# Matmuls on the weights during the gather and in two stops of the first chunks, and the first chunk's columns of the parts by themselves

## The diff under test

While the first tile's gathers are issued, TensorE runs three matmuls on the layer-2 weights after each gather from the eighth on; it is told of each by a semaphore that the gather's issue raises. Seven more such matmuls stand in iteration -1 and five in iteration 0, behind the first selection (`make_y(1, 0)`). Their output goes to a buffer that is started anew afterwards. The first quarter of the parts is made in two pieces: the 4 columns of the first chunk, then, behind ScalarE's work of iteration -1, the other 12; `neg1` of the first tile comes after these.

```diff
@@ -99,6 +99,8 @@
 LAST_PIECE = next(n for n, piece, *_ in MLP if piece == 2)
 
 EARLY = (2, 4)
+WARM_FROM, WARM = 8, 3
+FILL = {-1: 7, 0: 5}
 
 
 def dlrm_tower(nc, dense, ids, tables, W_top1, b_top1, W_top2, b_top2, W_top3,
@@ -201,6 +203,8 @@
         s_add1 = sem("s_add1")
         s_add2 = sem("s_add2")
         s_first = sem("s_first")
+        s_head = sem("s_head")
+        s_issued = sem("s_issued")
         s_parts = sem("s_parts")
         s_tp = sem("s_tp")
         s_stack = sem("s_stack")
@@ -285,10 +289,11 @@
 
         @block.gpsimd
         def _(pool):
-            def gather(f, to=land):
+            def gather(f, to=land, issued=None):
                 nc.gpsimd.indirect_dma_start(
                     to[:, f, 0:D], None, tables[f],
-                    bass.IndirectOffsetOnAxis(idxs[:, f:f + 1].bitcast(U32), 0)).then_inc(s_gath, 16)
+                    bass.IndirectOffsetOnAxis(idxs[:, f:f + 1].bitcast(U32), 0),
+                    engine_sem=issued).then_inc(s_gath, 16)
 
             def next_rows(t):
                 pool.wait_ge(s_gath, t * (16 * FIELDS))
@@ -343,7 +348,7 @@
             nc.gpsimd.tensor_copy(idxs[:, :], idx[:, 0, :]).then_inc(s_idxs, 1)
             pool.wait_ge(s_idxs, 1)
             for f in range(FIELDS):
-                gather(f, to=emb)
+                gather(f, emb, s_issued)
             next_rows(1)
             for f in range(0, 8):
                 gather(f)
@@ -392,6 +397,11 @@
                 nc.scalar.activation(to[:, m, 0:hi - lo], mlp_bank(n)[:, 0:hi - lo], ACT.Relu,
                                      bias=bias[:, m:m + 1]).then_inc(s_act, 1)
 
+        def spin(times):
+
+            for _ in range(times):
+                nc.tensor.matmul(acc2[:, 1, :], w2h[:, 0, :], flat(w2h)[:, 0:N], start=True, stop=True)
+
         def pe_iteration(pe, c, g, t):
             parity = g % 2
             here, before = acc2[:, parity, :], acc2[:, 1 - parity, :]
@@ -450,7 +460,10 @@
                 chunk = (g + 1) % PER_TILE
                 if chunk % (PER_TILE // QUARTERS) == 0:
                     later = 1 if g + 1 >= PER_TILE else 0
-                    pe.wait_ge(s_parts, QUARTERS * (t + later) + chunk // (PER_TILE // QUARTERS) + 1)
+                    if c >= 0:
+                        pe.wait_ge(s_parts, QUARTERS * (t + later) + chunk // (PER_TILE // QUARTERS) + 1)
+                if c == -1:
+                    pe.wait_ge(s_head, 1)
                 if live(c):
                     pe.wait_ge(s_x, 2 * c + 2)
                     pe.wait_ge(s_z1, c + 1)
@@ -468,6 +481,7 @@
                 if live(c - 1):
                     pe.wait_ge(s_whole, c)
                 make_y(1, 0)
+                spin(FILL.get(c, 0))
             if live(c - 1):
                 use_round(c - 1, E)
                 use_round(c - 1, B)
@@ -511,6 +525,10 @@
             pe.wait_ge(s_w1, 1)
             pe.wait_ge(s_w2, 6)
             pe.wait_ge(s_cast, 2)
+
+            for f in range(WARM_FROM, FIELDS):
+                pe.wait_ge(s_issued, f)
+                spin(WARM)
             for c in range(-1, PER_TILE):
                 pe_iteration(pe, c, c, 0)
             for t in range(1, TILES - 1):
@@ -601,9 +619,6 @@
                 round_part(c, Z)
                 round_part(c, Y)
                 round_part(c, X)
-            if g == -1:
-                for half in range(2):
-                    negate(act, neg1, 0, s_neg1, s_emb, half)
             if isinstance(c, int) and c in (CHUNKS - 1, CHUNKS):
                 for n in range(EARLY[0]) if c == CHUNKS - 1 else range(*EARLY):
                     act_dense(act, n)
@@ -615,12 +630,18 @@
             nc.scalar.copy(sel[:, :, :], sel32[:, :, :]).then_inc(s_cast, 1)
             act.wait_ge(s_gath, 16 * FIELDS)
             first = [emb_top[:, :, 0:QD]] + [top(rest, FIELDS) for rest in head_rest]
-            for k in range(PARTS):
-                if k:
-                    act.wait_ge(s_first, k)
-                done = nc.scalar.copy(parts[:, 0:QD, k, :], first[k].rearrange("p f d -> p d f"))
-            done.then_inc(s_parts, 1)
-            for c in range(-1, PER_TILE):
+
+            for n, d in enumerate((slice(0, DD), slice(DD, QD))):
+                for k in range(PARTS):
+                    if k:
+                        act.wait_ge(s_first, 2 * n + k)
+                    done = nc.scalar.copy(parts[:, d, k, :], first[k][:, :, d].rearrange("p f d -> p d f"))
+                done.then_inc(s_parts if n else s_head, 1)
+                if n == 0:
+                    act_iteration(act, -1, -1, 0)
+            for half in range(2):
+                negate(act, neg1, 0, s_neg1, s_emb, half)
+            for c in range(PER_TILE):
                 act_iteration(act, c, c, 0)
             for t in range(1, TILES - 1):
                 for g in range(PER_TILE):
@@ -735,9 +756,11 @@
             dve.wait_ge(s_cast, 2)
             dve.wait_ge(s_w2, 6)
             dve.wait_ge(s_gath, 16 * FIELDS)
-            nc.vector.tensor_tensor(head_rest[0], emb[:, :, 0:QD], emb_top[:, :, 0:QD], ALU.subtract).then_inc(s_first, 1)
-            dve.wait_ge(s_first, 1)
-            nc.vector.tensor_tensor(head_rest[1], head_rest[0], top(head_rest[0], FIELDS), ALU.subtract).then_inc(s_first, 1)
+            for n, d in enumerate((slice(0, DD), slice(DD, QD))):
+                nc.vector.tensor_tensor(head_rest[0][:, :, d], emb[:, :, d], emb_top[:, :, d], ALU.subtract).then_inc(s_first, 1)
+                dve.wait_ge(s_first, 2 * n + 1)
+                nc.vector.tensor_tensor(head_rest[1][:, :, d], head_rest[0][:, :, d], top(head_rest[0], FIELDS)[:, :, d],
+                                        ALU.subtract).then_inc(s_first, 1)
             for c in range(-1, PER_TILE):
                 dve_iteration(dve, c, c, 0)
             for t in range(1, TILES - 1):
```

## The program it belongs to

```python
e = jnp.stack([tbl_0[ids[:, 0]], ..., tbl_31[ids[:, 31]]], axis=1)      # (1024, 32, 64)
def _cin_layer(h, h0, W, b):
    Wr = W.reshape(W.shape[0], Hn, Mn)
    x = jnp.einsum('bhd,bmd,ohm->bod', h, h0, Wr) + b[None, :, None]
    return jax.nn.relu(x)
x1 = _cin_layer(h0, h0, W1, b1)
next_hidden, direct1 = x1[:, :64], x1[:, 64:]
direct2 = _cin_layer(next_hidden, h0, W2, b2)
z = jnp.sum(jnp.concatenate([direct1, direct2], axis=1), axis=-1)
h = jnp.concatenate([z, dense_ctx], axis=1)
h = jnp.maximum(h @ W_top1 + b_top1, 0.0)
h = jnp.maximum(h @ W_top2 + b_top2, 0.0)
y = h @ W_top3
```

## Where the time went without the edit

| what | value |
|---|---|
| time, median of 3 runs (lowest to highest) | 2203.86 us (2203.41 to 2206.22) |
| the profiled execution: its time, its span | 2205.06 us, 2203.3 us |
| busy share of the span: PE, DVE, POOL, ACT | 97%, 86%, 85%, 72% |
| share of PE in the chain that ended last | 95% |
| PE busy in the stretch 1000 to 1100 us | 98.09 us |
| PE busy in the stretch 0 to 40 us | 0.00 us |
| first and last gather of the first tile issued at | 3.68 us and about 43.5 us, one each 1.25 us |

### Profiler output for the unedited kernel

How to read it: one execution, slowest core, us unless ns; L and a number is a source line. 1 busy time by engine, 2 the same in 40 slices (tenths; PEclk the granted TensorE clock), 3 DMA queues, 4 the chain that set the end, 5 groups by cost and what they waited for, 6 DMA issues and landing times.

```text
span 2203.3 us, 24806 instructions
## 1 busy us (share of the span) xinstructions
PE 2137.9 (97%) x8428; PEld 1436.0 (65%) x8428; DVE 1888.2 (86%) x1950; ACT 1586.0 (72%) x1816; POOL 1875.6 (85%) x1052
## 2 busy tenths in 40 slices
PE   0999999999999999999999999999999999999999
PEld 0566666666666666666666666666666666666665
DVE  2889899889998899888898889988898888998882
ACT  1776777777776777767777777777777778777663
POOL 7888898898998899888898889889898887777772
PEclk9999999999999999999999999999999999999999
DMA  3667767677666776677766686677776676666662
GB/s 80 161 148 168 182 150 154 144 187 168 150 150 151 181 169 150 148 164 167 165 151 147 167 189 143 150 155 175 169 160 145 149 184 162 146 142 144 151 140 55
DMA packets 113200, 339.33 MB, mean 154 GB/s; under 512 B 22641, under 2 KB 23409, under 8 KB 110130
## 3 DMA queue, kind: packets, MB, share of 16 engines
q0 software_dynamic: 47360, 226.53, 51.4%
q1 hardware_dynamic: 65714, 111.22, 15.7%
HBM read 11.56 MB, written 0.00 MB: 5 GB/s over the span
## 4 chain that ended last, share of the span: by engine, by line
PE 95%; POOL 1%; DMA 1%; DVE 1%; issue 1%; ACT 1%; SPq 0%
PE misc L405 20%; PE acc L414 20%; PE acc L422 20%; PE acc L415 20%; PE ybank L400 5%; PE acc L480 5%; POOL emb L289 1%; PE misc L466 1%; PE misc L488 1%; PE misc L458 1%; PE ybank L380 1%; DMA xr<-xr 1%; DVE raw L643 1%; PE misc L380 0%; ACT xr L563 0%
## 5 line engine op out<-in xcount | busy, mean ns | idle before, releaser
L313 POOL TENSOR_TENSOR low<-raw,high 128x1024 fp32r<-128x1024 f32 (+1 forms) x512 | 1424.2, 2785 | 149.1 <-PE acc L422 114.9
L558 ACT CAST high<-raw 128x1024 fp32r<-128x1024 f32 (+1 forms) x512 | 565.4, 1152 | 311.9 <-DVE raw L643 307.1
L643 DVE TENSOR_TENSOR raw<-ybank,xr 128x1024 f32<-128x1024 f32 (+1 forms) x512 | 671.9, 1353 | 21.1 <-DMA xr<-xr 9.5
L414 PE MATMUL acc<-high,w2h 128*128 128x512 f32 x1152 | 516.4, 448 | 0.0
L405 PE MATMUL misc<-whole,w1t 128*128 128x512 f32 x1024 | 484.0, 595 | 0.0
L643 DVE TENSOR_TENSOR sums<-ybank,xr 128x1536 f32<-128x1536 f32 x256 | 447.4, 1748 | 9.5 <-DMA minus<-sums 8.3
L415 PE MATMUL acc<-high,w2l 128*128 128x512 f32 x1152 | 454.3, 394 | 0.0
L556 ACT ACTIVATE minus<-sums 128x1536 fp32r<-128x1536 f32 x256 | 381.4, 1490 | 3.6 <-PE acc L422 0.5
L647 DVE TENSOR_TENSOR whole<-ybank,bsb 128x512 f32<-128x512 f32 x512 | 328.7, 683 | 54.3 <-ACT bsb L576 51.4
L422 PE MATMUL acc<-low,w2h 128*128 128x512 f32 x1152 | 354.9, 416 | 0.0
L307 POOL DMA_DIRECT2D minus<-sums x256 | 281.8, 1101 | 77.7 <-PE acc L415 66.4
(11 more groups left out here) (75 smaller groups left out, 1852.5 us busy)
## 6 DMA issues: line engine op xcount, KB each, us to landing
minus<-sums POOLq DMA_DIRECT2D x256, 768.0 KB, 6.8
xr<-xr SPq DMA_DIRECT2D x128, 224.0 KB
xr<-xr SPq DMA_DIRECT2D x128, 192.0 KB
xr<-xr SPq DMA_DIRECT2D x128, 160.0 KB, 2.5
emb<-neg POOLq DMA_DIRECT2D x16, 1024.0 KB, 6.8
xr<-xr SPq DMA_DIRECT2D x128, 96.0 KB, 2.4
xr<-xr SPq DMA_DIRECT2D x128, 64.0 KB
emb<-land SPq DMA_DIRECT2D x7, 1024.0 KB, 4.6
```

Source lines behind the costliest of these rows:

```text
L313: nc.gpsimd.tensor_tensor(rest_of(k), product_of(k), round_of(k).bitcast(F32), ALU.subtract)\
L414: nc.tensor.matmul(psum, weights[:, w, :], round_of(k)[:, i, :], start=first and i == 0, stop=False)
L558: nc.scalar.copy(round_of(k), product_of(k)).then_inc(s_round[k], 1)
L643: nc.vector.tensor_tensor(product_of(k), y, x, ALU.mult).then_inc(s_product[k], 1)
```

## Expected

TensorE sets the pace from about 80 us, and the head's serial chain decides when chunks 0 and 1 start. Savings of 1.7, 1.8 and 1.0 us sum to 4.5, giving 2199.4 us, range 2195.8 to 2202.6.

## On the chip

About level: a run takes 0.31% more time than it did.

The changed kernel took 2211.45 us (median; 2209.45 to 2214.17), the kernel before, run beside it, 2204.21 us: ratio 1.0031, 95% interval 1.0020 to 1.0042. It is slower by about 7 us. The profiled execution took 2211.19 us, its span was 2209.4 us (before 2205.06 and 2203.3).

What follows compares the result with a forecast made beforehand.

Steps and rivals of the forecast that it cites:

- The sum: Head before the full stream: parts 1.7, clock in chunk -1 1.8, clock in chunk 0 1.0; 4.5 us saved in all.
- Each microsecond taken off [the head] should shift the full stream after it.: Head's serial chain up to chunk 0 and chunk 1: time saved there moves the stream equally, if GpSimd can follow.
- The sum's first two terms: Head: 1.7 us from shorter copies of the parts; 1.8 us in chunk -1 from faster matmuls, shorter transposes and selections.
- GpSimd as the limit: Head: GpSimd's DMA for A and first long subtraction can come about 2 to 3 us earlier, so most savings survive.
- A held clock worth 1.0 us in chunk 0: Chunk 0's six layer-1 matmuls: a held clock gives up to 1.9 us, half counted because TensorE mostly waits for products.
- The rival: the semaphores on the gathers: Head's 32 gathers: 0.3 us more each adds 9.6 us, giving about 2209; chance of slower 0.06.

## Review

### Why the prediction was wrong

It forecast 2199.4 us, 4.5 us faster; the time was 2211.45 us. The sum counted only the shortening of the head (all that runs ahead of the full stream). It gave the extra matmuls a cost of nothing outside the head, and so left out what decided: their instructions move the places in the stream where TensorE's instruction packets are fetched.

**Main cause.** The 84 filling matmuls and their 84 weight loads shift TensorE's instruction stream by 168 instructions, and with it the 16,384-byte packets that fetch it, by 1.26 chunks. Two DMAs of 1 MB per tile add to the rows. The rotation of `xr` that follows each (six DMAs of SyncE whose copies VectorE's products need) is delayed by them already: in the kernel before, the first product that needs it starts 5.15 to 5.80 us after the rotation's first issue in 12 of 14 cases, where 5.06 is the undisturbed value (the other two: 6.43, and 6.64 with a packet in it). Where a packet falls into such a rotation in the changed kernel it is 6.6 to 7.0 us, VectorE's products come late, and TensorE, which has no slack, waits. Before, one of these 14 rotations had a packet in its first 5 us; after, four. With 44 discarded short matmuls more, which bring the shift to 256 instructions, one whole packet, the same changed kernel took 2204.24 us instead of 2211.45 (the kernel before beside it: 2204.87). That is the number that shows it. The counter-test, the kernel before with 168 discarded instructions and nothing else changed, rose from 2204.87 to 2208.40 us. When the two adding DMAs of each later tile were issued 3.4 and 4.3 us earlier, the changed kernel took 2202.84 and the kernel before 2202.49 us: with the adding DMAs further ahead there is hardly a difference.

The Trainium skill, "Runtime: NRT & Kernel Launch", section "Instruction fetch mechanics", says that an engine's instruction memory is refilled in 16 KiB blocks of 256 instructions over a DMA queue of the sequencer's own, and that the cost is mostly hidden. The traces agree on the block (16,384 bytes; with 256 instructions more, the packets came back to their places to 0.01 chunk on average). On the cost they show one that the section does not name: TensorE is not seen to wait for its instructions, but data DMAs that it waits for are late when a block is fetched among them beside a 1 MB DMA.

**"Each microsecond taken off [the head] should shift the full stream after it."** This is the step of the sum that failed in the head itself. The sum's first two terms were right: the copies of the parts took 1.17 instead of 3.04 us (1.7 saved was forecast, 1.9 came), and chunk 0's `xr` was ready 3.3 us earlier (3.5 forecast). But chunk 0's rotation then started 2.1 instead of 5.9 us behind the first adding DMA, its first product came 7.45 instead of 3.6 us after its issue, and chunk 1's `xr` began 1.1 us later than before. An instruction packet lay in this rotation as well. With the 44 discarded matmuls more there was none, the product came after 6.30 us, the six layer-1 matmuls that end the head took 2.97 us, and chunk 1's `xr` began 0.8 us earlier than before. So without a packet there, 0.8 of the 3.3 us were left. That the packet made the difference fits the main cause, but it rests on one profile of each. Issuing that add 4.4 us later in the head only moved the wait to the third copy of the rotation, and chunk 1 came 0.9 us earlier than in the changed kernel, with the time unmoved at 2211.54 us. The prediction counted GpSimd as the limit, with its first two steps 2 to 3 us earlier (one came 1.3 us earlier, the other 0.55 us later), and did not look at what shares the DMA engines.

**A held clock worth 1.0 us in chunk 0.** It was not held: the granted clock at 70 to 75 us is 0.50 in both, and those six matmuls took 3.99 us in the changed kernel, 3.42 before. TensorE ran 0.44 us between 65 and 70 us, since it waited for the delayed products; the five filling matmuls lay at 61 to 62 us, ahead of that wait.

**The rival: the semaphores on the gathers.** It fell. The gathers stay about 1.25 us apart, and the last one is issued at 44.00 instead of 43.77 us (the "about 43.5" of the table before is this 43.77). The kernel became slower, by another way than the one named.

**What stays open.** The shift alone, put into the kernel before, cost 3.5 us, and undoing it in the changed kernel gave back 7.2. In the profiles 1.7 us of the latter lie in the head, where the kernel before had no packet in chunk 0's rotation with the shift or without it. Most of the rest of the difference is one rotation, in the 13th iteration of the fifth tile: 1.8 us were lost there in the kernel before with the shift, 4.85 us in the changed kernel, where the last copies of the rotation were later still and the granted clock fell to 0.50 (seen between 1327 and 1330 us) after TensorE's idle time. Which rotation goes that far is not fixed by the packets alone: with the head's add later, packets lay in the same four rotations, but 5.17 us were lost in the 11th iteration of that tile, again with a granted clock of 0.50 (1292 to 1295 us), and 1.86 in the 13th. Why was not settled. Nor was it shown which of the 16 DMA engines the packet shares with the rotation; that it delays the pieces on one engine by its 0.95 us is argued from the sizes only.

### What to carry to other kernels

Work that is off the critical path still has instructions, and these move every later instruction fetch of that engine. In a long unrolled kernel with no slack, test a change against the same change with some discarded instructions ahead of the stream, up to one fetch packet's worth, before its time is put down to what it does. What helped here is distance: a large DMA that need not be late is issued well ahead of the short transfers that an engine waits for. Two moved lines took 2.5 us off the kernel before and 8.6 us off the changed one, packets and all. And shortening a serial head brings its transfers closer to those that were issued at a fixed time, so ask which transfer will now stand behind which.

### What the runs showed of the hardware

TensorE's instruction packets (16,384 bytes, 67 in the run, 256 instructions apart, 0.2% of the DMA engines' time) were found in chunks that lost up to 5 us, through transfers already delayed by a 1 MB DMA. In 19 rotations of the changed kernel without such a DMA just ahead, a packet made no product late.

In the changed kernel the granted clock fell in the middle of the stream, after TensorE had waited 2.12 and 0.74 us: it was at 0.50, the 1.2 GHz level, between 1327 and 1330 us, and at 0.79 on average in the 5 us from 1328 us. The kernel before shows 1.00 in all stretches of 100 us from 100 us on.
